# Output products of a state-space layer: the decay-matrix products of a tile first, then its carried-state products

### What does this kernel compute?

```python
def step(state, inputs):
    dA_t, dt_t, x_t, B_t, C_t = inputs
    state = dA_t[:, :, None, None] * state + (dt_t[:, :, None] * x_t)[..., None] * B_t[:, None, None, :]
    y_t = jnp.einsum('bhpn,bn->bhp', state, C_t)
    return (state, y_t)
...
y = jnp.moveaxis(ys, 0, 1) + Dp[None, None, :, None] * xh
y = y.reshape(b, l, D_INNER)
y = y * jax.nn.silu(z)
y = y * jax.lax.rsqrt(jnp.mean(y * y, -1, keepdims=True) + EPS) * rms_w
return y @ out_w.T
```

### What does the change do?

For tiles 1, 2 and 3 the eight decay-matrix products (four sequences, two heads) are issued first and then the eight carried-state products. Tile 0, which waits for `cs` sequence by sequence, keeps its order. A bank's accumulation is started only by the products of the first sequence.

```diff
-                for b in range(NB):
-                    at = slice(b * P, (b + 1) * P)
-                    if t == 0:
-                        pe.wait_ge(cs_done, NB * n + b + 1)
+
+                def within(b):
                     for odd in range(2):
                         half = slice(HD * odd, HD * odd + HD)
-                        nc.tensor.matmul(to[half, at], dtx[:, b, 2 * t + odd, :], m[:, b, 2 * t + odd, :],
-                                         start=True, stop=False, skip_group_check=True)
+                        nc.tensor.matmul(to[half, b * P:(b + 1) * P], dtx[:, b, 2 * t + odd, :], m[:, b, 2 * t + odd, :],
+                                         start=b == 0, stop=False, skip_group_check=True)
+
+                def carried(b):
                     for odd in range(2):
                         half = slice(HD * odd, HD * odd + HD)
-                        last = nc.tensor.matmul(to[half, at], state[p][half, b, t, :], cs[half, b, t, :],
+                        made = nc.tensor.matmul(to[half, b * P:(b + 1) * P], state[p][half, b, t, :], cs[half, b, t, :],
                                                 start=False, stop=True, skip_group_check=True)
+                    return made
+
+                if t == 0:
+                    for b in range(NB):
+                        pe.wait_ge(cs_done, NB * n + b + 1)
+                        within(b)
+                        last = carried(b)
+                else:
+                    for b in range(NB):
+                        within(b)
+                    for b in range(NB):
+                        last = carried(b)
                 last.then_inc(y_ready, 1)
```

### Where does the old version spend its time?

How to read it: one execution, slowest core, us unless ns; L and a number is a source line. 1 busy time by engine, 2 the same in 40 slices (tenths; PEclk the granted TensorE clock), 3 DMA queues, 4 the chain that set the end, 5 groups by cost and what they waited for, 6 DMA issues and landing times. The chain is left out here.

```text
span 2402.8 us, 37459 instructions
## 1 busy us (share of the span) xinstructions
PE 2101.5 (87%) x12544; PEld 1403.9 (58%) x12544; DVE 1569.2 (65%) x3503; ACT 1266.6 (53%) x2237; POOL 935.5 (39%) x840
## 2 busy tenths in 40 slices
PE   5899899999999998999988899999986688888887
PEld 4565555555555555556555555556553566766665
DVE  4666766566666655666666666656652688888885
ACT  3655565555555555566555655556641254455553
POOL 3455555444554543444445444434442011111111
PEclk8899999888898988999999999989996599999999
DMA  3011101100010111111111110110003111111110
GB/s 121 14 32 41 48 31 35 31 31 31 31 31 31 31 31 31 32 32 32 31 34 53 31 35 31 31 31 31 22 26 93 36 53 53 52 52 43 45 35 18
DMA packets 87250, 91.68 MB, mean 38 GB/s; under 512 B 4928, under 2 KB 82448, under 8 KB 87184
## 3 DMA queue, kind: packets, MB, share of 16 engines
q1 hardware_dynamic: 79360, 79.46, 10.2%
q10 hardware_dynamic: 7824, 11.37, 1.9%
HBM read 57.26 MB, written 25.17 MB: 34 GB/s over the span
## 5 line engine op out<-in xcount | busy, mean ns | idle before, releaser
L374 PE MATMUL L_front<-L_uhi,L_whi 128*128 128x512 f32 x576 | 274.6, 477 | 46.6 <-DVE L_xc L1043 46.2
L828 POOL TENSOR_TENSOR L_yg<-L_yg,L_sz 128x512 f32<-128x512 f32 x128 | 163.5, 1277 | 354.9 <-DVE L_yg L1070 354.9
L677 ACT ACTIVATE L_sz<-L_front,L_pbias 128x512 f32<-128x512 f32 x128 | 88.0, 687 | 348.8 <-PE L_front L374 348.8
L490 PE MATMUL L_ybank<-L_m,L_dtx 128*64 128x128 f32 x2048 | 254.1, 331 | 0.2 <-DVE L_yg L1070 0.2
L1555 POOL TENSOR_TENSOR M_rstd<-M_var,M_power 128x4 f32<-128x4 f32 x64 | 70.7, 1105 | 461.3 <-DVE M_var L156 461.3
L494 PE MATMUL L_ybank<-L_cs,L_state 64*64 64x128 f32 x2048 | 248.7, 324 | 0.0
L374 PE MATMUL L_front<-L_ulo,L_whi 128*128 128x512 f32 x576 | 245.2, 426 | 0.0
L374 PE MATMUL L_front<-L_uhi,L_wlo 128*128 128x512 f32 x576 | 245.1, 426 | 0.0
L836 POOL TENSOR_TENSOR L_xc<-L_xpad,L_vec 128x512 f32<-128x512 f32 x160 | 165.7, 1039 | 195.6 <-ACT L_xpad L643 195.2
L1055 DVE TENSOR_TENSOR L_m<-L_dbank,L_gm 128x512 f32<-128x512 f32 x256 | 172.4, 684 | 100.1 <-ACT L_dbank L683 100.1
L512 PE MATMUL L_mix<-L_wo,L_yg 128*128 128x256 f32 x1024 | 234.3, 382 | 0.8 <-DVE L_state L1078 0.8
(11 more groups left out here) (175 smaller groups left out, 4801.2 us busy)
## 6 DMA issues: line engine op xcount, KB each, us to landing
h<-L_hres SPq DMA_DIRECT2D x32, 512.0 KB, 3.0
L_hin<-in_x SPq DMA_DIRECT2D x16, 512.0 KB, 4.6
L_hres<-in_x SPq DMA_DIRECT2D x16, 512.0 KB, 3.9
L_cc<-L_xc ACTq DMA_DIRECT2D x64, 128.0 KB, 2.3
L_hin<-h SPq DMA_DIRECT2D x16, 512.0 KB, 4.6
L_hres<-h SPq DMA_DIRECT2D x16, 512.0 KB, 3.7
M_hin<-h SPq DMA_DIRECT2D x16, 512.0 KB, 3.8
M_xin<-in_x SPq DMA_DIRECT2D x16, 512.0 KB, 4.7
```

The source lines that it names most:

```text
L374: last = nc.tensor.matmul(to[:, :], ww[:, kd, tile * P:(tile + 1) * P], a[:, kd, :], start=i == 0, stop=i == len(passes) - 1)
L490: nc.tensor.matmul(to[half, at], dtx[:, b, 2 * t + odd, :], m[:, b, 2 * t + odd, :], start=True, stop=False, skip_group_check=True)
L828: nc.gpsimd.tensor_tensor(yg[:, t, :], yg[:, t, :], sz[:, t, :], ALU.mult).then_inc(y_gated, 1)
```

### How long did it take before?

| what | value |
|---|---|
| time, median of 3 runs | 2385.95 us (2383.59 to 2392.53) |
| profiled execution, time and span | 2404.55 us, 2402.8 us |
| TensorE matmul busy, share of the span | 2101.5 us, 87% |
| VectorE, ScalarE, GpSimd busy | 65%, 53%, 39% |
| L490, decay-matrix products, busy | 254.1 us in 2048 passes |
| L494, carried-state products, busy | 248.7 us in 2048 passes |

### Did it help?

The edit saved 4.7% of the run time.

The changed kernel takes 2281.06 us (median of 10 executions, 2275.92 to 2281.74), the kernel before 2391.02 us beside it (10 executions, 2383.59 to 2412.14). The ratio is 0.9529, with a 95% interval of 0.9506 to 0.9551: about 110 us less.

The account below looks back on a forecast made before the run. The prediction took TensorE to set the time in the Mamba layers (busy 54.89 of 60 us). Saving 84 us over 96 tiles, less a little returned as waits, gave 2304 us, with 2270 to 2345 us eight times in ten.

Parts of the forecast that it names:

- The size of one tile: In output tiles 1 to 3, six fewer changes of kind at 0.145 us: 0.87 us a tile, 84 us in 96.
- The clock term: In low-clock stretches a group takes 0.62 us and more is saved, but they last as long and slow other work.
- The waits: Before the carry products, where TensorE already stands 2.34 us for VectorE, about 2 of 84 us comes back.
- VectorE's slack: During the outputs VectorE was taken as nearly idle, busy 5.53 of 16 us, so it could follow shorter tiles.

### Why was the prediction right in direction and range, and short in size?

- **Main cause.** The gain comes from fewer changes of TensorE's array shape. The decay-matrix products use the array as 128 rows by 64 columns, the carried-state products as 64 by 64, and each change from one to the other costs 0.15 us, in which the weight loads stand (gaps of 0.17 us). Two runs show it. With the old alternating order kept and only the carried-state products given the other kind's shape, a group of four passes (one sequence's two products of a kind) fell from 0.367 to 0.218 us and the kernel took 2255.0 us. With the shapes kept and the kinds alternating again, on columns that never follow one another, the gain vanished: 2404.57 us, 1.0008 of the kernel before. Six changes fewer in each of 96 tiles are 85 us of TensorE's time, of which 60 us reach the kernel's time at equal clock. The Trainium skill, "TensorEngine Tiling (Array Packing)", section Key Properties, says that changing the tiling mode, not just the tile, drains TensorE; by that rule these traces agree, with 0.15 us lost at each change at the full clock.
- **The size of one tile was predicted right.** The forecast read from the state and result products that two products on halves of the array overlap, so that a group needs 0.222 us and loses 0.145 us at each change: 0.87 us a tile and 84 us in 96 tiles. Measured: 0.218 us, 0.15 us, and 2.05 instead of 2.94 us a tile, 0.89 us and 85 us.
- **The clock term failed.** The forecast said that the low-clock stretches would last as long and only slow other work instead. They did not: in the Mamba layers TensorE stood at 1.2 GHz for 273 us before and for 147 us after. What that is worth was measured by filling TensorE's two longest waits with spare products, which holds the clock at 0.99 in both kernels: the kernel before gained about 70 us by it (2324.58 us), the changed kernel 17 us (2264.22 us). So the bare change of order is worth 60 us, the distance of the two filled kernels, and by subtraction about 50 us of the measured 110 us came by way of the clock.
- **The waits were undersized and named in the wrong place.** The forecast let about 2 of 84 us come back, at VectorE's work before the carry products (which spread the factors that `cs` is made from), and held that VectorE could follow during the outputs. The wait before the carry products stayed at 2.34 us. Two new ones came instead, 10.5 and 9.1 us in all from 100 to 1600 us, right inside the outputs. At equal clock 85 - 60 = 25 us of the saving come back, and in the filled kernels TensorE is 22 us longer idle. The timeline of VectorE in the changed kernel shows why:

```profile
406.70 0.26 DVE L992 COPY L_sums<-L_front 128x96 f32<-128x96 f32 x1 [0.65 <-PE L_front L392]
...
408.28 0.75 DVE L1051 SCALAR_TENSOR_TENSOR L_front<-L_front,L_vec,L_xc 128x512 f32<-128x512 f32 x1
...
409.86 0.75 DVE L1055 SCALAR_TENSOR_TENSOR L_xc<-L_xpad,L_vec,L_front 128x512 f32<-128x512 f32 x1
410.52 0.74 DVE L1082 SCALAR_TENSOR_TENSOR L_yg<-L_xc,L_vec,L_ybank 128x512 f32<-128x512 f32 x1
```

- From 406.70 to about 411.3 VectorE works with hardly a pause: the split of the sums, the last convolution, and only then the `skip` that empties tile 1's bank. Tile 1's products ended at 405.72, but its bank is free 5.5 us later, and tile 3 needs it. The forecast took VectorE's slack from a stretch in which it was busy for 5.53 of 16 us, but there TensorE stood at clock 0.51 and took nearly twice as long for its tiles. At the full clock, in the kernel before with its waits filled, VectorE was busy for 7.13 of 11.32 us over tiles 1 to 3, and this `skip` ended at 1219.69 us, 0.09 us before tile 3 began. So the average load hid a serial chain that already had next to no room, and shorter tiles laid it bare.
- **Part of the good number is luck.** The two misses point opposite ways: about 50 us more from the clock and 23 us more in waits than the 2 us allowed. Against the forecast saving of 82 us they left an error of 28 us; the clock alone would have brought the forecast to about 2254 us, below its range.
- **What stays open.** Why the low stretches became shorter is not settled. In the kernel before, the clock fell ahead of the outputs of one item, at about 409.3 us, and stayed low through tiles 0, 1 and 2 and the projection behind them, to 429.7 us, while TensorE waited for no other engine (from 414 to 430 us busy 16.00 of 16 us, clock 0.51). In each of the traces without spare products the clock falls 32 times between 100 us and the last transpose of L442 (twice where the two waits are filled), but it differs how many of these stretches last ten microseconds and more: eleven in the kernel before, five in the one that alternates on other columns, two in the one that alternates with one shape, and one in the changed kernel, with 273, 208, 143 and 147 us at the low level. The repeated executions agree: their mean clock lies between 0.900 and 0.925 in the two kernels that change shape all through the tiles, and between 0.932 and 0.938 in the other two. So the long stretches go with the changes of shape and not with alternation as such. But changes of shape do not always hold the clock down. In a later item of the kernel before, it fell at 1218.3 us, at the same point of the program, and was back in the middle of tile 0:

```profile
1219.21 0.70 PE L490 MATMUL L_ybank<-L_m,L_dtx 128*64 128x128 f32 x4
...
1221.70 0.44 PE L490 MATMUL L_ybank<-L_m,L_dtx 128*64 128x128 f32 x4
```

- A kernel without the changes of shape also has shorter items, and no run separates the two. So the clock's share of about 50 us is measured, as a difference between runs, and how the changes of shape act on the clock is only argued.

### What carries over to other kernels?

Where products of different contraction or output width alternate on TensorE, look at the distance between the starts of groups and at the gaps of the weight loads: a fixed gap wherever the shape changes is the price of the changes, and grouping by shape, or giving both kinds one shape, takes it out. Giving both one shape was worth more here (2255.0 us), but that run summed both heads' carried state, so it prices the changes and is no replacement. When an engine's stage gets shorter, add up the serial chain of the engine that empties its buffers, at the clock that the stage will have, and not its average load; and put the clock into the sum as a term of its own.

### What did the runs show of the hardware that had not been expected?

- TensorE counted as busy all through the time lost at changes of shape: 16.00 of 16 us in a stretch of alternating tiles, small sums and one projection, and no idle time before any of their groups. Only the distance between the starts of groups and the weight loads' gaps of 0.17 us showed it. The Trainium skill, "Trainium Kernel Development and Optimization", section Performance Expectations, calls matmul busy time a bad metric because matmuls are pipelined; by that rule this trace agrees.
- Spare work made a kernel faster: twelve useless passes in two waits of each item took 2.9% off the kernel before (ratio 0.9712), because the mean clock over the Mamba layers went from 0.92 to 0.99.
- Two 64-by-64 products of the two heads, on different rows and columns of the array, overlap as fully as two 128-by-64 ones: sixteen passes take 1.02 us in either kind, one change of shape included.
